# The FFN of an attention, LSTM and FFN kernel: quantized values written as bytes of f16 cells, maxima by one transposition, products shared six and six

## The chip, the core and the metric

One NeuronCore of one Trainium2 chip runs the whole kernel in one launch. The metric is the time of one execution on the device in microseconds (us); lower is better. The engines are named as the profile names them: PE (TensorE matmuls), PEld (its weight loads), DVE (VectorE), ACT (ScalarE), POOL (GpSimd), SP (the queue of the loads and stores).

## What is computed

The input is 16 sequences of 128 tokens with 128 features. The output is `x1 + ffn(lstm(x1))`, where `x1 = x + attention(modulated x)`. Only the FFN is touched by the change; its reference, shortened, is:

```
def act_fake_quant(x, clip_factor):            # one scale for the whole tensor
    scale = sigmoid(clip_factor) * max(abs(x)) / 127
    return clip(round(x / scale), -128, 127) * scale
def weight_fake_quant(w):                      # one scale per row
    scale = max(abs(w), axis=1) / 127
    return clip(round(w / scale), -128, 127) * scale
xq = act_fake_quant(x, clip_x)                 # x: 2048 tokens x 128
h = silu(xq @ wq_gate.T) * (xq @ wq_up.T)      # 352 hidden columns
hq = act_fake_quant(h, clip_down)
out = hq @ wq_down.T
```

The maximum over all of `x` must be known before the first value of `xq` can be made, and the maximum over all of `h` before the first value of `hq`.

## The kernel before

Features lie on the 128 partitions and tokens along the free axis. The order of work on each engine is written out by hand, and semaphores join the engines. After the loads, the modulation and the first of four attention blocks, the kernel runs the 128 steps of the LSTM one after the other. Each step is a chain of PE (12 small matmuls, L1380), ACT (tanh of the gates, L989), DVE (L1905, L1908), ACT (tanh of the cell, L994) and DVE (L1917, the new hidden value in f16). The other three attention blocks, the preparation of the FFN weights and the maxima of the hidden values (`hid_max`, L1925) are cut into pieces that each step's `side`, `side_a` and `side_b` put into the gaps. PE also gets matmuls of zeros (`FILLER`, L1445), a number per step, after its side work and ahead of the next step's matmuls.

The FFN follows the last step. `TOK` = 2048 tokens are cut into `NQUAD` = 4 quads of 512 (`QUAD`), and the 352 hidden columns into `IC` = 3 chunks of 128, 128 and 96, worked in the `ORDER` 2, 0, 1 (the one of 96 first). A unit is one quad and one chunk; there are twelve.

1. The largest |x|: DVE reduces the last piece of the hidden values (L1925) and all pieces (L1941). PE turns the column of 128 maxima into one row (L1468), DVE reduces that row on one partition (L1936), and PE spreads the result to all partitions by a matmul with a row of ones (L1470). DVE makes the scale and its reciprocal (L1938, L1939).
2. `xq` by quads: ACT multiplies and adds `MAGIC` = 1.5 * 2^23, which rounds to an integer (L1003); DVE clips (L1951); DVE subtracts `MAGIC` and writes bf16 (L1953).
3. Per unit, PE makes gate and up (two matmuls, L1486) in a pair of PSUM banks, of which there are three. For chunks 2 and 0 ACT does the silu (L1014) and copies up (L1016), and POOL multiplies the two (L636). For chunk 1 ACT does the silu (L1021) and DVE multiplies, reading up from PSUM (L1972). DVE takes the largest |h| of each unit (L1963).
4. The largest |h| as in 1 (L1980, L1468, L1936, L1470, L1938, L1939).
5. `hq` in eight pieces (`PIECES_H`: three of the first quad, the two middle quads whole, three of the last): ACT (L1026), DVE clips (L1985), POOL subtracts `MAGIC` (L644), but for one middle quad, where DVE does (L1988).
6. Down: three matmuls per quad (L1498) sum in one bank; DVE scales and adds `x1` (L1992); SP stores the quad (L522).

## Time and profile before

| | us |
|---|---|
| median of three runs | 325.02 |
| the runs | 322.17, 325.23, 325.02 |
| the profiled execution | 323.77 |
| its span, first to last instruction | 322.0 |
| around the span | 1.77 |
| first step of the LSTM (first L1905) | 53.86 |
| last hidden value, then the FFN (L1919) | 284.44 |
| end of the last L1992 | 318.66 |

Times in the rows count from the start of the span. The FFN takes from 284.44 to the end, 37.6 us of 322.0; what lies ahead of it is nearly all LSTM. The mean granted TensorE clock was 0.916 of full speed. Matmuls are pipelined: the time of a merged row runs from the first start to the last modelled end, and the distance of two starts tells the rate.

### The profile page before, as it was taken

To read this page: it belongs to the slowest core of one execution; us is meant where nothing else is said; L and a number is where in the kernel's file an instruction comes from. 1 tells how busy PE (TensorE), PEld (TensorE's weight loads), DVE (VectorE), ACT (ScalarE), POOL (GpSimd) and SP (SyncE) were. 2 spreads that over 40 slices of the span, in tenths; PEclk is the share of its full clock that TensorE was granted. 3 is DMA by queue.
4 is the path that set the end of the run, shared out by engine and by line. 5 is a ranking of instruction groups with operands and counts; after the bars stand their busy time and mean duration, and the time that the engine had idled before them with its cause. 6 is when DMAs were issued, how large, how long until landed. Compare 5 with 4: busy or idle time off the path is not lost.

```text
span 322.0 us, 9371 instructions
## 1 busy us (share of the span) xinstructions
PE 261.6 (81%) x3555; PEld 159.8 (50%) x3556; DVE 227.1 (71%) x1085; ACT 182.2 (57%) x560; POOL 46.9 (15%) x95
## 2 busy tenths in 40 slices
PE   6878878998889989999898999887878777746243
PEld 2445654885565656666555666654443444421100
DVE  4877974678677778887578887656665655467775
ACT  7556954565667876756644675563244232269480
POOL 6713330000002000000200000010000000007533
PEclk9999969599799899999879999999799999998755
DMA  4700000000000000000000000000000000000003
GB/s 106 191 1 5 3 0 0 3 4 2 3 3 2 2 3 2 3 3 2 2 0 3 2 3 3 2 2 2 1 2 1 2 3 0 2 0 1 0 0 130
DMA packets 3772, 4.04 MB, mean 13 GB/s; under 512 B 1168, under 2 KB 2448, under 8 KB 3728
## 3 DMA queue, kind: packets, MB, share of 16 engines
q1 hardware_dynamic: 3360, 3.28, 3.7%
q8 instruction: 28, 0.46, 0.6%
q10 hardware_dynamic: 368, 0.16, 0.2%
q14 instruction: 16, 0.13, 0.1%
...
## 4 chain that ended last, share of the span: by engine, by line
PE 38%; DVE 33%; ACT 17%; issue 7%; POOL 2%; DVEq 0%; ACTq 0%; POOLq 0%
PE bank L1380 18%; ACT tanh_c L994 7%; DVE prod L1905 6%; DVE h_hi L1917 6%; DVE gates_sb L1908 5%; ACT gates_sb L989 5%; PE bank L1445 4%; DVE neg_max L1688 3%; PE bank L1282 2%; PE bank L1224 2%; DVE h_ffn L1985 2%; ACT xT_sb L1014 2%; PE bank L1093 1%; PE bank L1289 1%; ACT xT_sb L1016 1%
## 5 line engine op out<-in xcount | busy, mean ns | idle before, releaser
L1445 PE MATMUL bank<-ident_b,zero_w 128*128 128x512 bf16 x217 | 66.8, 399 | 0.0
L989 ACT ACTIVATE gates_sb<-bank 128x64 f32<-128x64 f32 x128 | 28.6, 223 | 62.7 <-PE bank L1380 59.8
L1380 PEld LDWEIGHTS bank<-h_hi,wh_hi 128*128 128x128 f16 x508 | 22.6, 98 | 76.3 <-DVE h_hi L1917 72.6
L1380 PE MATMUL bank<-h_hi,wh_hi 128*128 128x16 f16 x508 | 33.0, 173 | 27.2 <-DVE h_hi L1917 24.9
L1905 DVE SCALAR_TENSOR_TENSOR prod<-gates_sb 128x32 f32<-128x32 f32 x128 | 24.6, 192 | 35.7 <-ACT gates_sb L989 31.1
L994 ACT ACTIVATE tanh_c<-gates_sb 128x16 f32<-128x16 f32 x128 | 27.6, 216 | 39.0 <-DVE gates_sb L1908 35.6
L1917 DVE TENSOR_TENSOR h_hi<-o_scaled,tanh_c 128x16 f16<-128x16 f32 x128 | 22.5, 176 | 23.5 <-ACT tanh_c L994 22.3
L1380 PE MATMUL bank<-h_lo,wh_hi 128*128 128x16 f16 x508 | 32.8, 173 | 0.0
L1380 PE MATMUL bank<-h_hi,wh_lo 128*128 128x16 f16 x508 | 31.1, 169 | 0.0
L781 ACT ACTIVATE probs<-bank,gain_max 128x512 f32<-128x512 f32 (+1 forms) x44 | 29.1, 669 | 0.1
L1688 DVE TENSOR_REDUCE neg_max<-bank 128x4 f32<-128x384 f32 (+3 forms) x44 | 27.8, 637 | 0.9 <-PE bank L1114 0.9
L1282 PE MATMUL bank<-x1T,wx_sb 128*128 128x128 f32 x128 | 26.4, 311 | 0.0
L1921 DVE TENSOR_TENSOR h_lo<-hidden,h_hi 128x16 f16<-128x16 f32 x128 | 22.4, 175 | 4.4
L1908 DVE SCALAR_TENSOR_TENSOR gates_sb<-prod 128x16 f32<-128x16 f32 x128 | 22.4, 175 | 4.4
L1445 PEld LDWEIGHTS bank<-ident_b,zero_w 128*128 128x128 bf16 x217 | 18.4, 99 | 13.1 <-issue 4.8
L1380 PEld LDWEIGHTS bank<-h_lo,wh_hi 128*128 128x128 f16 x508 | 21.3, 97 | 3.1
L1910 DVE TENSOR_SCALAR o_scaled<-gates_sb 128x16 f32<-128x16 f32 x128 | 21.8, 170 | 0.0
L1380 PEld LDWEIGHTS bank<-h_hi,wh_lo 128*128 128x128 f16 x508 | 21.8, 96 | 0.0
L1919 DVE TENSOR_TENSOR hidden<-o_scaled,tanh_c 128x16 f32<-128x16 f32 x128 | 21.6, 169 | 0.0
L636 POOL TENSOR_TENSOR h_ffn<-xT_sb 96x512 f32<-96x512 f32 (+1 forms) x8 | 10.0, 1265 | 74.3 <-ACT xT_sb L1016 74.3
L1282 PEld LDWEIGHTS bank<-x1T,wx_sb 128*128 128x128 f32 x128 | 18.6, 196 | 3.8 <-issue 3.5
L1289 PE MATMUL bank<-zero_w 128*128 128x512 bf16 x65 | 18.6, 436 | 1.2 <-DVE one L1744 1.2
...
## 6 DMA issues: line engine op xcount, KB each, us to landing
...
ffn_nat<-w_gate SPq DMA_DIRECT2D x1, 128.0 KB, 3.7
ffn_nat<-w_up SPq DMA_DIRECT2D x1, 128.0 KB, 3.5
...
```

The source lines that it names most:

```text
L781: A.activation(probs[0:keys, n % 2, g, :], bank[COL_BANKS[k][g]][0:keys, :], ACT.Exp, scale=gain_max[0:keys, 2:3]).then_inc(probs_ready, 1)
L989: A.activation(gates_sb[:, now, 0:GATES * B], bank[(t // BANK_STEPS) % 2][:, slot:slot + GATES * B], ACT.Tanh, scale=scale).then_inc(gates ...
L994: A.activation(tanh_c[:, :], gates_sb[:, nxt, GATES * B:], ACT.Tanh, scale=0.5).then_inc(tanh_done, 1)
L1282: return E.matmul(out, wx_sb[:, g * P:(g + 1) * P], x1T[:, chunk * BANK_STEPS:(chunk + 1) * BANK_STEPS, :], start=False, stop=False, skip_ ...
L1289: E.matmul(bank[dst][:, :], zero_w[:, :], zero_w[:, :].unsqueeze(1).broadcast_to([P, 4, P]), start=not keep, stop=not keep, skip_group_che ...
L1380: ins = E.matmul(bank[dst][:, col:col + B], w[:, g * P:(g + 1) * P], h[:, part, :], start=False, stop=True, skip_group_check=True)
L1445: E.matmul(bank[1 - ((t + 1) // BANK_STEPS) % 2][:, :], zero_w[:, :], ident_b[:, :].unsqueeze(1).broadcast_to([P, 4, P]), start=False, sto ...
L1688: V.tensor_reduce(neg_max[:, per * u:per * (u + 1), g], bank[ROW_BANKS[k][g]][:, 0:per * keys].rearrange("p (b k) -> p b k", b=per), AX.X, ...
L1905: V.scalar_tensor_tensor(out=prod[:, :], in0=G[:, now, 0:2 * B], scalar=1.0, in1=G[:, now, 3 * B:5 * B], op0=ALU.add, op1=ALU.mult).then_i ...
L1908: V.scalar_tensor_tensor(out=G[:, nxt, 4 * B:5 * B], in0=prod[:, B:2 * B], scalar=0.5, in1=prod[:, 0:B], op0=ALU.mult, op1=ALU.add).then_i ...
L1917: V.tensor_tensor(h_hi[:, now, :], o_scaled[:, :], tanh_c[:, :], ALU.mult).then_inc(hidden_hi, 1)
L1921: V.tensor_tensor(h_lo[:, now, :], hs, h_hi[:, now, :], ALU.subtract).then_inc(hidden_lo, 1)
```

## The change

- Rounding, clipping and the change of type become one operation. `xq` and `hq` are f16. Their cells are filled once with the f16 value 1024 (0x6400; two cells as one f32 word, `cells_1`) by eight ACT copies of 512 words in steps 106 to 113. Later one operation multiplies, adds 128 and writes an unsigned byte into the low byte of each cell, so that the cell reads 1024 + 128 + q.
- What the 1152 (`CELL_ZERO`) adds to each product is taken off again: for gate by a bias of the silu (`gu_bias`, from row sums `fsum` of the weights, made on DVE in steps 113 to 115); for up and down by a matmul of the same weights with a column of -1152 (`take_off`), one per unit ahead of its gate and up, and twelve ahead of the down matmuls. `fq` and `fqT` become f16.
- `xq`: quad 1 on ACT, the other three on DVE. `hq`: five units on ACT, three on DVE, four on POOL.
- The maxima: the last piece of hidden values is reduced in step 126, without the last step's 16 columns; after the last step one reduction takes those 16 and the rest's maximum. PE transposes the column of maxima spread to 128 columns, so that all partitions get the row at once, and DVE reduces it on all partitions. The sigmoid's last two operations move to step 126.
- Products: units 0, 1, 3, 4, 6 and 9 on DVE, the other six on POOL. There are four bank pairs in place of three.
- PE gets two matmuls of zeros behind the first transposition; `FILLER` loses four matmuls in steps 4 to 6 (1, 1, 2 become 0, 0, 0).

The core of the diff:

```
-        POOLED = IC - 1
-        PIECES_H = [(0, slice(k, k + 1)) for k in range(IC)] + [(c, slice(0, IC)) for c in range(1, NQUAD - 1)] + [
-            (NQUAD - 1, slice(k, k + 1)) for k in range(IC)]
-        ON_DVE = IC
+        HALVES = tuple((c, k) for c in range(NQUAD) for k in ORDER)
+        BY_POOL = tuple(n for n, who in enumerate("DDPDDPDPPDPP") if who == "P")
+        GATE_BANKS = (2, 4, 6, 0)
+        X_ACT = (1,)
+        Q_ACT = ((0, 1), (1, 1), (2, 1), (2, 0), (3, 1))
+        Q_DVE = ((0, 0), (1, 0), (3, 0))
+        Q_POOL = ((0, 2), (1, 2), (2, 2), (3, 2))
...
-            0, 0, 2, 0, 1, 1, 2, 1, 1, 1, 2, 0, 0, 2, 2, 0, 2, 1, 0, 0, 0, 0, 0, 2, 3, 3, 1, 0, 3, 0, 1, 0,
+            0, 0, 2, 0, 0, 0, 0, 1, 1, 1, 2, 0, 0, 2, 2, 0, 2, 1, 0, 0, 0, 0, 0, 2, 3, 3, 1, 0, 3, 0, 1, 0,
...
-            for n, (c, ks) in enumerate(PIECES_H):
-                if n == ON_DVE:
-                    continue
-                gp.wait_ge(hclip, n + 1)
-                G.tensor_scalar(hq[:, ks, tok], h_ffn[:, ks, tok], 1.0, -MAGIC, ALU.mult, ALU.add).then_inc(hq_ready, 1)
+            gp.wait_ge(xscales, 2)
+            for c, k in Q_POOL:
+                G.tensor_scalar(hq_bytes[0:rows, k, tok], h_ffn[0:rows, k, tok], xscale[0:rows, 5:6], 128.0,
+                                ALU.mult, ALU.add).then_inc(hq_pool, 1)
...
+                if CELLS_AT <= t < CELLS_AT + 8:
+                    A.activation(dst[:, at:at + 512], cells_1[:, :].broadcast_to([P, 512]), ACT.Copy).then_inc(cells_set, 1)
...
-                E.transpose(bank[0][0:1, 0:P], amax[:, 4 * n:4 * n + 1], ident_f[:, :]).then_inc(amax_row, 1)
-                pe.wait_ge(amax_one, n + 1)
-                E.matmul(bank[1][:, 0:1], ones_row[:, :], amax[0:1, 4 * n + 1:4 * n + 2], start=True,
-                         stop=True).then_inc(amax_all, 1)
+                E.transpose(bank[1][:, 0:P], amax[:, 4 * n:4 * n + 1].broadcast_to([P, P]), ident_f[:, :]).then_inc(amax_all, 1)
+
+            def take_off(dst, rows, w, ks):
+                for i, k in enumerate(ks):
+                    depth = P if w < 2 else unit_rows(k)
+                    E.matmul(bank[dst][0:rows, :], fqT[0:depth, w, k, 0:rows], minus_cell[0:depth, :].broadcast_to([depth, QUAD]),
+                             start=(i == 0), stop=False, skip_group_check=True)
...
+            for n in range(3):
+                up_ahead(n)
+            for n, (c, k) in enumerate(HALVES):
...
+                if n >= 3:
+                    up_ahead(n)
+                for m in range(2):
+                    ins = E.matmul(bank[gate + m][0:rows, :], fqT[:, m, k, 0:rows], xq[:, c * QUAD:(c + 1) * QUAD],
+                                   start=(m == 0), stop=True, skip_group_check=True)
...
             spread_max(1)
             for c in range(NQUAD):
+                take_off(OUT_BANKS[c], P, 2, range(IC))
+            for c in range(NQUAD):
+                for who, done in ((Q_DVE, hq_dve), (Q_ACT, hq_act), (Q_POOL, hq_pool)):
...
+            quantize(0)
+            quantize(1)
+            then(V.tensor_scalar(xscale[:, 2:3], fscale[:, 2, 0:1], xscale[:, 4:5], None, ALU.mult))
+            finish(0)
+            finish(1)
+            quantize(2)
+            finish(2)
+            finish(3)
```

The order of PE behind the last step's matmuls, before: the two steps of the spread maximum, then the units of the first two quads.

```order
L1468 MATMUL bank<-ident_f,amax 1x128 [waits amax_part]
L1470 MATMUL bank<-amax,ones_row 128x1 [waits amax_one]
L1486 MATMUL bank<-xq,fqT 96x512 [waits xq_ready,fqT_ready]
L1486 MATMUL bank<-xq,fqT 96x512
L1486 MATMUL bank<-xq,fqT 128x512 x4
L1486 MATMUL bank<-xq,fqT 96x512 [waits up_done,silu_done,xq_ready]
L1486 MATMUL bank<-xq,fqT 96x512
```

The same place now; L1503 is the transposition, L1534 the zeros, L1508 `take_off`, L1550 gate and up.

```order
L1503 MATMUL bank<-ident_f,amax 128x128 [waits amax_part,preact]
L1534 MATMUL bank<-zero_w 128x512 x2
L1508 MATMUL bank<-minus_cell,fqT 96x512 [waits fqT_ready,off_ready]
L1508 MATMUL bank<-minus_cell,fqT 128x512 x2
L1550 MATMUL bank<-xq,fqT 96x512 [waits xq_dve]
L1550 MATMUL bank<-xq,fqT 96x512
L1550 MATMUL bank<-xq,fqT 128x512 x4
L1508 MATMUL bank<-minus_cell,fqT 96x512 [waits xscales,amax_all,xq_act]
L1550 MATMUL bank<-xq,fqT 96x512 x2
L1508 MATMUL bank<-minus_cell,fqT 128x512 [waits h_done,silu_done]
```

One matmul in place of two makes the spread maximum, and five matmuls stand between it and the first gate; from the fourth unit on a take-off stands ahead of each unit, and it is the one that waits for its bank pair.

ACT in the FFN, before, from the dummy silu that loads the table to the first quad's last silu:

```order
L999 ACTIVATE silu_g<-clip_sb 128x2
L1003 ACTIVATE hidden<-hidden,xscale 128x512 [waits xscales]
L1003 ACTIVATE hidden<-hidden,xscale 128x512 x3
L1014 ACTIVATE xT_sb<-bank,gu_scale 96x512 [waits gateup,gu_scales]
L1016 ACTIVATE xT_sb<-bank,gu_scale 96x512
L1014 ACTIVATE xT_sb<-bank,gu_scale 128x512 [waits gateup]
L1016 ACTIVATE xT_sb<-bank,gu_scale 128x512
L1021 ACTIVATE silu_g<-bank,gu_scale 128x512 [waits gateup]
```

The same place now (L1055 is the silu of a unit of DVE, L1047 and L1049 the silu and the copy of a unit of POOL):

```order
L1032 ACTIVATE amax<-clip_sb 128x2
L1037 ACTIVATE xq<-hidden,xscale 128x512 [waits cells_set,xscales]
L1055 ACTIVATE silu_g<-bank,gu_bias,gu_scale 96x512 [waits gateup,gu_scales]
L1055 ACTIVATE silu_g<-bank,gu_bias,gu_scale 128x512 [waits gateup]
L1047 ACTIVATE xT_sb<-bank,gu_bias,gu_scale 128x512 [waits gateup]
L1049 ACTIVATE xT_sb<-bank,gu_scale 128x512
```

Three of ACT's four operations on `x` are gone, a quad costs 4 or 5 operations in place of 5, and each silu reads a second operand per partition, `gu_bias`.

DVE at the end, before, from the second maximum's reduction:

```order
L1980 TENSOR_REDUCE amax<-h_max 128x1 [waits hmaxed]
L1936 TENSOR_REDUCE amax<-bank 1x1 [waits amax_row]
L1938 TENSOR_SCALAR xscale<-bank,sig 128x1 [waits amax_all]
L1939 RECIPROCAL xscale<-xscale 128x1 [waits dve]
L1985 TENSOR_SCALAR h_ffn<-h_ffn 128x512 [waits hrounded] x3
L1985 TENSOR_SCALAR h_ffn<-h_ffn 128x3x512 [waits hrounded]
L1988 TENSOR_SCALAR mods<-h_ffn 128x3x512 [waits hclip]
L1985 TENSOR_SCALAR h_ffn<-h_ffn 128x3x512 [waits hrounded]
L1985 TENSOR_SCALAR h_ffn<-h_ffn 128x512 [waits hrounded] x3
L1989 TENSOR_SCALAR xscale<-fscale,xscale 128x1
L1992 SCALAR_TENSOR_TENSOR probs<-bank,xscale,x1T 128x512 [waits down_psum,dve]
L1992 SCALAR_TENSOR_TENSOR probs<-bank,xscale,x1T 128x512 [waits down_psum] x3
```

The same place now (L2084 quantizes, L2089 finishes a quad):

```order
L2076 TENSOR_REDUCE amax<-h_max 128x1 [waits hmaxed]
L2019 TENSOR_REDUCE amax<-bank 128x1 [waits amax_all]
L2020 TENSOR_SCALAR xscale<-amax,sig 128x1 [waits dve]
L2021 RECIPROCAL xscale<-xscale 128x1 [waits dve]
L2084 TENSOR_SCALAR mods<-h_ffn,xscale 128x512 [waits xscales]
L2084 TENSOR_SCALAR mods<-h_ffn,xscale 128x512
L2095 TENSOR_SCALAR xscale<-fscale,xscale 128x1
L2089 SCALAR_TENSOR_TENSOR probs<-bank,xscale,x1T 128x512 [waits down_psum,dve]
L2089 SCALAR_TENSOR_TENSOR probs<-bank,xscale,x1T 128x512 [waits down_psum]
L2084 TENSOR_SCALAR mods<-h_ffn,xscale 128x512
L2089 SCALAR_TENSOR_TENSOR probs<-bank,xscale,x1T 128x512 [waits down_psum] x2
```

DVE's nine operations on `h` become three, and the third now stands between the finishing of the second and third quad.

## Rows read from the trace of the kernel before

**Rows 1.** The page, chain that ended last, shares of the span by engine.

```profile
PE 38%; DVE 33%; ACT 17%; issue 7%; POOL 2%; DVEq 0%; ACTq 0%; POOLq 0%
```

**Rows 2.** Timeline of the FFN: start, us, engine, line, operation, [idle before, releaser].

```profile
284.74 0.28 DVE L1925 TENSOR_REDUCE hid_max<-hidden 128x1 f32<-128x128 f32 x1
...
285.27 0.27 PE L1468 MATMUL bank<-ident_f,amax 128*1 128x128 f32 x1 [1.02 <-DVE amax L1941]
...
286.41 0.22 DVE L1938 TENSOR_SCALAR xscale<-bank,sig 128x1 f32<-128x1 f32 x1 [0.47 <-PE bank L1470]
286.66 0.16 DVE L1939 RECIPROCAL xscale<-xscale 128x1 f32<-128x1 f32 x1
...
288.65 1.06 PE L1486 MATMUL bank<-xq,fqT 128*96 128x512 bf16 x2 [2.28 <-DVE xq L1953]
...
289.80 0.68 ACT L1014 ACTIVATE xT_sb<-bank,gu_scale 96x512 f32<-96x512 f32 x1 [0.39 <-PE bank L1486]
...
300.63 0.76 ACT L1021 ACTIVATE silu_g<-bank,gu_scale 128x512 f32<-128x512 f32 x1
...
303.99 0.17 DVE L1980 TENSOR_REDUCE amax<-h_max 128x1 f32<-128x12 f32 x1
...
306.02 6.72 ACT L1026 ACTIVATE h_ffn<-h_ffn,xscale 128x512 f32<-128x512 f32 x8 [4.63 <-DVE xscale L1939]
...
315.93 2.73 DVE L1992 SCALAR_TENSOR_TENSOR probs<-bank,xscale,x1T 128x512 f32<-128x512 f32 x4
```

**Rows 3.** Windows of the FFN: busy us (and count) per engine, PEclk third from the end.

```profile
291.00:292.00 1.00, 1.00 (x3) 0.23 (x2) 0.00 (x0) 1.00 (x3) 0.86 (x1) 0.58 0.00 0
...
299.00:300.00 1.00, 0.55 (x2) 0.13 (x2) 1.00 (x3) 1.00 (x3) 0.62 (x2) 1.00 0.00 0
...
302.00:303.00 1.00, 0.00 (x0) 0.00 (x0) 1.00 (x3) 0.00 (x0) 0.24 (x1) 0.54 0.00 0
```

**Rows 4.** Groups by form, 284 to 322: busy us, mean ns of one.

```profile
L636 POOL TENSOR_TENSOR h_ffn<-xT_sb 128x512 f32<-128x512 f32 x4 | 5.1, 1266 | 0.0
L1963 DVE TENSOR_REDUCE h_max<-h_ffn 128x1 f32<-128x512 f32 x8 | 5.1, 672 | 0.0
...
L644 POOL TENSOR_SCALAR mods<-h_ffn 128x512 bf16<-128x512 f32 x6 | 4.0, 687 | 5.4 <-DVE h_ffn L1985 5.4
...
L1972 DVE SCALAR_TENSOR_TENSOR h_ffn<-bank,gu_scale,silu_g 128x512 f32<-128x512 f32 x4 | 3.0, 752 | 3.0 <-ACT silu_g L1021 3.0
...
L1951 DVE TENSOR_SCALAR hidden<-hidden 128x512 f32<-128x512 f32 x4 | 1.7, 422 | 0.5 <-ACT hidden L1003 0.5
```

**Rows 5.** Timeline of PE and DVE around the fillers of steps 4 to 6.

```profile
66.03 0.38 PE L1445 MATMUL bank<-ident_b,zero_w 128*128 128x512 bf16 x1
66.25 0.25 PE L1380 MATMUL bank<-h_hi,wh_hi 128*128 128x16 f16 x4
...
69.85 0.17 DVE L1917 TENSOR_TENSOR h_hi<-o_scaled,tanh_c 128x16 f16<-128x16 f32 x1
...
70.38 0.25 PE L1380 MATMUL bank<-h_hi,wh_hi 128*128 128x16 f16 x4
```

**Rows 6.** Timeline of side work in late LSTM steps, on ACT and on DVE.

```profile
231.87 0.55 DVE L1883 TENSOR_REDUCE fmax<-ffn_nat 128x3 f32<-128x384 f32 x1
232.56 0.19 DVE L1905 SCALAR_TENSOR_TENSOR prod<-gates_sb 128x32 f32<-128x32 f32 x1
...
261.31 0.79 ACT L971 ACTIVATE fqT<-bank 128x768 bf16<-128x768 bf16 x1
262.25 0.22 ACT L989 ACTIVATE gates_sb<-bank 128x64 f32<-128x64 f32 x1 [0.16 <-PE bank L1380]
```

**Rows 7.** Groups by form of ACT, whole span: one operand per partition and none.

```profile
L781 ACT ACTIVATE probs<-bank,gain_max 128x512 f32<-128x512 f32 x28 | 18.5, 671 | 0.1
...
L772 ACT ACTIVATE h_ffn<-bank 128x512 f16<-128x512 f32 x13 | 7.6, 581 | 1.3 <-PE bank L1128 1.3
```

**Rows 8.** Groups by form of POOL, whole span: its slowest operation.

```profile
L575 POOL TENSOR_TENSOR demod<-demod,minus_half 128x16 f32<-128x16 f32 x1 | 3.1, 3088 | 2.0 <-DVE demod L1764 2.0
```

314 lines of the change are left out of this document (192 added, 122 removed).

## The prediction, made before the changed kernel had run

> **What bounds the kernel now.** I read the chain that ended last first, then the timeline of the FFN, its windows for the granted clock, the groups by form, and at last the side work in the LSTM. The chain gives PE 38%, DVE 33%, ACT 17% [rows 1]: no engine bounds the kernel, a hand-over does. In the LSTM that is one step after another; in the FFN it is two barriers (the maximum of x, the maximum of h) and three stages around them. So I price the FFN by the times at which its stages hand over, before and after [rows 2]: the first maximum goes to PE at 285.27, the first gate matmul starts at 288.65, ACT's first silu at 289.80, ACT's last one at 300.63, the second maximum is known to DVE at 303.99, quantizing starts at 306.02, the first quad is finished from 315.93 on and the fourth ends at 318.66. The reader should see three long stretches: 4.5 us from the maximum to the first silu, 14.2 us of units, 12.6 us from the scale to the last finished quad.
>
> TensorE's clock matters too. It was at half (1.2 GHz) for the first gate matmuls and came back in the window 291 to 292 (mean 0.58), after 3 us in which PE ran matmuls without a break; with PE busy for only 0.55 of a us it stayed full at 299 to 300; it fell in 302 to 303, some 2 us after the last gate matmul, and was not seen full again [rows 3]. A matmul of 512 columns takes 0.43 us at half (512 / 1.2 GHz; the two of 288.65 took 1.06 with their latency [rows 2]) and 0.22 at full (66.03 to 66.25 [rows 5]).
>
> **The change part by part.** All times below are those of the profiled execution, without the gain in the LSTM, which comes last.
>
> *From the last hidden value to PE.* The reduction of 128 columns (0.28) leaves the path; a short one takes the place of L1941. The transposition then starts at 284.99 in place of 285.27. The second trip through PE goes, and with it the 0.47 that DVE sat idle ahead of L1938 [rows 2]. Loading 128 columns of weights in place of one I put at 0.1; no row here has that form on the path, and I bound it by 0 and 0.3. The reciprocal, at its end 286.82 before, ends at 286.82 - 0.28 - 0.47 + 0.10 = 286.17. Moving the sigmoid and the last piece's reduction to step 126 costs nothing: 0.28 and three short operations fill the gap ahead of L1905, which took 0.55 for L1883 without delay [rows 6].
>
> *Quantizing x.* Three operations on two engines become one. L1951 took 0.422 [rows 4], so the first quad is ready at 286.17 + 0.04 + 0.42 = 286.63, and with 0.15 for the hand-over PE starts at 286.78, against 288.65. No row writes bytes. The nearest rows are 0.42 (same shape, f32 out) and 0.67 for one element per cycle (L1963); below nothing I exclude, since the elements read are the same. I take 0.42. The Trainium skill, "VectorE: DVE Perf Modes", section "The perf-mode tier table", gives a `tensor_scalar` from f32 in SBUF two elements per cycle, as L1951's 0.42 shows beside L1963's 0.67; whether bytes with gaps keep that, no run here shows. By 0.67 the sum below would be 0.25 worse here and once more at the third h piece of DVE.
> PE's five matmuls ahead of the first gate (two zeros, three take-offs) run from 285.5 and take 5 x 0.22 = 1.1 at full clock: done at 286.6, in time. No row reads one column 512 times as a moving operand, as the take-offs do; the nearest is L1445, 128 columns read four times, at the full rate. I take its 0.22; the other bound, 0.43, costs what half clock costs in the first two rivals. At half they would take 2.15 and end at 287.6; that is the first rival.
>
> *First silu.* Two matmuls at full and their latency take 0.6; meanwhile DVE makes `gu_scale` and `gu_bias` in three short operations, about 0.2 each with their waits. Both give 287.45, against 289.80: 2.35 gained so far.
>
> *The units.* ACT ran its 20 operations from 289.80 to 300.63 without a gap: 10.83 / 19 = 0.57 apart [rows 2]. Now there are 18: six units cost one, six cost two. The last starts at 287.45 + 17 x 0.57 = 297.14 and ends 0.76 later, 297.90. Each of the twelve silus has a second operand per partition. L781 with one takes 0.671, L772 with none 0.581 [rows 7]: 0.09 for one, in duration; whether it shows in the distance of starts no row tells. Bounds 0 and 12 x 0.09 = 1.08; I take the middle, 0.54: 298.44. The Trainium skill speaks against the change here: "ScalarE: Activation LUTs", section "What ACT_TABLE_LOAD costs", lets each [128,1] pointer operand add about 93 ns. The trace agrees in duration; by that rule in full the sum is 0.5 us worse, without it 0.5 better.
> The last unit is POOL's: 1.27 for the product [rows 4] and 0.07 for the hand-over give 299.78, one reduction of 0.67 and hand-overs 300.5, the second maximum, against 303.99. DVE has 6 products (0.75) and 12 reductions (0.60 apart) in 11.7 at most; from its first silu at 288.2 that ends at 299.9, so DVE is late by no more than POOL. PE has 33 matmuls behind 286.8: 7.3 us at full, well covered. POOL's six products take 7.6 and are covered as well. What else is queued: from unit 4 on each take-off waits for the silu and the product four units back, and gate stands behind it in PE's queue; with four pairs of banks where three were, that wait reaches farther back.
>
> *Second maximum to scale.* 303.99 to 306.02 is 2.03. The second trip goes here too, at the half clock; I take the same 0.47 and add 0.1: 1.66. Quantizing h starts at 302.16, against 306.02.
>
> *The tail.* Down no longer waits for three engines in turn: ACT makes five pieces in 5 x 0.67 (L781), POOL four in 4 x 0.69 [rows 4 and 7], both done by 305.6. PE is the late one. Its twelve take-offs start behind the transposition at 301.3. PE has been idle since about 296, so they begin at half, as in the rows; I let the clock return after 3.4 us (the 3 us of rows 3 and a little): 8 x 0.43 + 4 x 0.22 = 4.3, until 305.6. Three down matmuls at full and their latency: 306.4. Then DVE finishes quads 0 and 1 (0.66 apart, as the 2.73 of four shows), quantizes its third piece (0.45, at 307.7), PE does the last three matmuls (0.65 and 0.35 for hand-overs) at 308.2 to 309.2, and the last quad ends 0.75 later: 309.95, against 318.66. The store behind it is the same.
>
> *In the LSTM.* Four fillers go. In step 4 the filler at 66.03 held the next matmuls until 66.25, 0.22; the one in step 5 is alike. In the third case the hidden value was there at 70.02 and the matmuls came at 70.38: 0.31 beyond the usual 0.05. Together 0.75 [rows 5]. Eight ACT copies of 512 words fit where one of 768 took 0.79 and left 0.16 idle ahead of the next tanh; two reductions of 384 on DVE fit where L1883 did [rows 6]. If that cover were gone, each would delay a step by at most its own 0.6.
>
> *Sum.* 318.66 - 309.95 = 8.71 in the FFN and 0.75 in the LSTM, 9.46 of the profiled 323.77: 314.3. The median of the runs is 1.25 above the profiled execution and the runs spread over 3.06, so I move halfway to the median: **315.0 us**.
>
> **The rivals.**
> *Half clock through the units.* PE's activity between 284 and 287 is thin, and the clock might fall as it did at 288. Then 33 matmuls take 33 x 0.43 = 14.2 from 287.6, PE becomes the bound, the last unit's matmuls end at 301.8, and silu, copy, product and reduction (0.6 + 0.7 + 1.3 + 0.8) give the second maximum at 305.2, 4.7 later than forecast: 319.7. For it: the half clock seen at 288.65. Against it: before, PE ran nothing but the spread maximum for 4 us ahead of that, now it has the transposition, five matmuls and nine more without a pause, and the clock held with PE half busy [rows 3].
> *Half clock to the end.* If the take-offs do not bring the clock back, they take 5.2 in place of 4.3, and six down matmuls on the path 0.21 more each with the latency: 2.7 in all, 317.7. For it: the trace before ended at half. Against it: twelve matmuls without a break are longer than the 3 us that sufficed at 288.6.
> *Slower than before.* POOL's byte operation is the one that nothing bounds from above: L644 to bf16 took 0.69, but the power of L575 took 3.09 for 16 elements [rows 8]. The fourth piece is ready at 302.2 + 4p and the last quad ends 1.8 later (matmul, hand-overs, finishing). That meets the old end, with the LSTM's 0.75 in hand, when p = (318.66 + 0.75 - 304.0) / 4 = 3.9 us; from there the kernel is slower, and at p = 5 by 4.6: 329 us.
> *The change does not do what it says.* The bytes could cost DVE and ACT more than the operations they replace: with 0.67 on DVE and 1.27 (L636) on POOL the sum loses 0.5 and POOL, done at 307.3, still is not late. So this ends within the forecast's range.
>
> **How the numbers follow.** Forecast 0.60; half clock to the end 0.23; half clock through the units 0.11; slower 0.04; 0.02 for what I have not seen. The forecast's own range is 312.5 to 317 (the 0.54 of the silus, 0.5 of the byte writes, 1.25 of the median, and 1.8 if the clock is full for all take-offs, 12 x 0.22 in place of 4.3). Taking in the second case at 317.7 and most of the third at 319.7, the range is 311.8 to 320.3. A change by 1% (3.25 us) is about what a measurement of this kernel can tell from no change: faster than 321.8 are the forecast, the second case and nearly all of the third, 0.92; within 1% 0.04; slower 0.04.
>
> **What would show it.** In the profile after: the transposition 0.3 earlier behind the last hidden value, the first gate matmul about 1.9 earlier and ACT's first silu about 2.3; ACT's operations still 0.57 to 0.66 apart without gaps; the second maximum about 3.5 earlier than 303.99 on the same scale; twelve take-offs of which the first take 0.43 and the last 0.22; the finishing of the first quad right behind the first three down matmuls. It is wrong if the PEclk row shows half between 285 and 297, if take-offs ahead of gate hold ACT, or if POOL's byte pieces take over 1.5 us each, which is where they become the last to arrive.

## The result and the profile after

The changed kernel took **314.79 us** (median of 4 runs, 311.15 to 317.81) beside 325.12 for the kernel before (4 runs, 322.17 to 325.25): ratio 0.961, 95% interval 0.952 to 0.971 (here and below, intervals leave out runs more than 1.5% above the fastest of their kernel). Timed again (the last experiment) it had a median of 315.63 in 6 runs beside 323.13 for the kernel before in 11: ratio 0.979, 0.974 to 0.984. The prediction was 315.0.

The profiled execution is the slowest of the four: 317.81, a span of 316.0, a mean clock of 0.933. Its span is 6.0 shorter than the span of before, but its FFN, from the last hidden value to the end, took 28.69 (287.31 to 316.0) where it took 37.56: 8.87 shorter. The rest of the kernel was 2.87 longer. So I compare by distances from the last hidden value, and come back to the rest of the kernel below.

The timeline of the changed kernel's FFN (start, us, engine, line, operation, then the idle time before it and what ended it) answers [rows 2]:

```profile
287.31 0.17 DVE L2001 TENSOR_TENSOR hidden<-o_scaled,tanh_c 128x16 f32<-128x16 f32 x1
...
287.91 0.29 PE L1503 MATMUL bank<-ident_f,amax 128*128 128x128 f32 x1 [0.79 <-DVE amax L2025]
...
288.81 0.16 DVE L2021 RECIPROCAL xscale<-xscale 128x1 f32<-128x1 f32 x1
...
289.01 0.49 DVE L2032 TENSOR_SCALAR xq<-hidden,xscale 128x512 uint8<-128x512 f32 x1
...
289.56 1.50 PE L1550 MATMUL bank<-xq,fqT 128*96 128x512 f16 x6 [0.27 <-DVE xq L2032]
...
290.29 1.44 ACT L1055 ACTIVATE silu_g<-bank,gu_bias,gu_scale 96x512 f32<-96x512 f32 x2 [0.55 <-PE bank L1550]
...
300.45 0.82 ACT L1047 ACTIVATE xT_sb<-bank,gu_bias,gu_scale 128x512 f32<-128x512 f32 x1
301.11 0.73 ACT L1049 ACTIVATE xT_sb<-bank,gu_scale 128x512 f32<-128x512 f32 x1
...
303.94 0.17 DVE L2076 TENSOR_REDUCE amax<-h_max 128x1 f32<-128x12 f32 x1
304.25 0.39 PE L1503 MATMUL bank<-ident_f,amax 128*128 128x128 f32 x1 [5.13 <-DVE amax L2076]
304.44 4.39 PE L1508 MATMUL bank<-minus_cell,fqT 128*128 128x512 f16 x12
...
305.45 3.17 ACT L1061 ACTIVATE mods<-h_ffn,xscale 128x512 uint8<-128x512 f32 x5 [3.61 <-DVE xscale L2021]
305.45 1.33 DVE L2084 TENSOR_SCALAR mods<-h_ffn,xscale 128x512 uint8<-128x512 f32 x2
305.52 3.15 POOL L667 TENSOR_SCALAR mods<-h_ffn,xscale 96x512 uint8<-96x512 f32 x4 [2.34 <-DVE xscale L2021]
...
309.58 0.75 DVE L2089 SCALAR_TENSOR_TENSOR probs<-bank,xscale,x1T 128x512 f32<-128x512 f32 x1 [2.69 <-PE bank L1565]
...
312.31 0.75 DVE L2089 SCALAR_TENSOR_TENSOR probs<-bank,xscale,x1T 128x512 f32<-128x512 f32 x1 [0.26 <-PE bank L1565]
```

The three stretches that the prediction read in [rows 2] have become 2.4 (4.5 before; 287.91 to 290.29), 13.7 (14.2; to 303.94) and 7.6 (12.6; 305.45 to 313.06). Where to look: on the tail's bracket "2.69 <-PE bank L1565" ahead of the first finish. The byte pieces on ACT, DVE and POOL are quick; DVE waits for PE, and PE spends 4.39 on the take-offs.

| us behind the last hidden value | before | predicted | after |
|---|---|---|---|
| transposition starts | 0.83 | 0.55 | 0.60 |
| reciprocal ends | 2.38 | 1.73 | 1.66 |
| first gate matmul | 4.21 | 2.34 | 2.25 |
| first silu | 5.36 | 3.01 | 2.98 |
| last operation of the units on ACT starts | 16.19 | 13.24 | 13.80 |
| second maximum | 19.55 | 16.06 | 16.63 |
| quantizing h starts | 21.58 | 17.72 | 18.14 |
| first quad's finish | 31.49 | 21.96 | 22.27 |
| last finish ends | 34.22 | 25.51 | 25.75 |
| end of the span | 37.56 | | 28.69 |

The windows of the changed kernel (busy us and count of PE, PEld, DVE, ACT, POOL; the granted clock stands third from the end) answer to [rows 3]:

```profile
290.00:291.00 1.00, 1.00 (x6) 0.52 (x5) 0.92 (x3) 0.71 (x2) 0.00 (x0) 1.00 0.03 8
...
303.00:304.00 1.00, 0.00 (x0) 0.00 (x0) 0.75 (x2) 0.00 (x0) 0.18 (x1) 1.00 0.00 0
304.00:305.00 1.00, 0.75 (x3) 0.45 (x4) 0.39 (x2) 0.00 (x0) 0.00 (x0) 0.66 0.00 0
306.00:307.00 1.00, 1.00 (x4) 0.30 (x3) 0.90 (x2) 1.00 (x3) 1.00 (x2) 0.50 0.00 0
308.00:309.00 1.00, 1.00 (x6) 0.48 (x5) 0.00 (x0) 0.62 (x2) 0.68 (x2) 1.00 0.00 0
```

The clock is full through all the units, where before it was at half when they began. PE idles 5.13 ahead of the second transposition, the clock falls just ahead of the first take-off (0.66 is the mean of the window in which it falls), and it is full again for the down matmuls. The groups by form give what one operation took, beside [rows 4] and [rows 7]:

```profile
L1047 ACT ACTIVATE xT_sb<-bank,gu_bias,gu_scale 128x512 f32<-128x512 f32 x6 | 4.8, 796 | 0.0
...
L1049 ACT ACTIVATE xT_sb<-bank,gu_scale 128x512 f32<-128x512 f32 x6 | 4.3, 709 | 0.0
L1061 ACT ACTIVATE mods<-h_ffn,xscale 128x512 uint8<-128x512 f32 x5 | 3.2, 712 | 3.6 <-DVE xscale L2021 3.6
L667 POOL TENSOR_SCALAR mods<-h_ffn,xscale 96x512 uint8<-96x512 f32 x4 | 3.2, 805 | 2.3 <-DVE xscale L2021 2.3
...
L2084 DVE TENSOR_SCALAR mods<-h_ffn,xscale 128x512 uint8<-128x512 f32 x3 | 1.8, 632 | 0.0
...
L2032 DVE TENSOR_SCALAR xq<-hidden,xscale 128x512 uint8<-128x512 f32 x3 | 1.4, 487 | 0.1
```

### The profile page after: what moved, and what is told of

Its sections match the earlier page's. It is cut to its first block, busy times and chain, and to the rows that moved or that the text cites. A ratio compares the mean times of both kernels' runs of the same rounds, so it can differ in the third digit from the quotient of the medians.

```text
span 316.0 us, 9409 instructions
## 1 busy us (share of the span) xinstructions
PE 264.5 (84%) x3574; PEld 163.1 (52%) x3574; DVE 222.0 (70%) x1083; ACT 180.8 (57%) x560; POOL 42.0 (13%) x90
## 4 chain that ended last, share of the span: by engine, by line
PE 41%; DVE 32%; ACT 17%; issue 7%; DMA 1%; POOL 1%; ACTq 0%; DVEq 0%
PE bank L1415 18%; ACT tanh_c L1027 7%; DVE prod L1987 6%; DVE h_hi L1999 6%; ACT gates_sb L1022 6%; DVE gates_sb L1990 6%; PE bank L1480 4%; DVE neg_max L1755 3%; PE bank L1317 3%; PE bank L1324 2%; PE bank L1128 1%; PE bank L1508 1%; DMA w_nat<-w_qkv 1%; PE bank L1259 1%; PE bank L1145 1%
## 5 line engine op out<-in xcount | busy, mean ns | idle before, releaser
L1480 PE MATMUL bank<-ident_b,zero_w 128*128 128x512 bf16 x213 | 65.4, 400 | 0.0
L1022 ACT ACTIVATE gates_sb<-bank 128x64 f32<-128x64 f32 x128 | 28.7, 224 | 61.0 <-PE bank L1415 58.2
L1999 DVE TENSOR_TENSOR h_hi<-o_scaled,tanh_c 128x16 f16<-128x16 f32 x128 | 22.4, 175 | 23.7 <-ACT tanh_c L1027 22.4
L1317 PE MATMUL bank<-x1T,wx_sb 128*128 128x128 f32 x128 | 27.7, 323 | 0.0
L1317 PEld LDWEIGHTS bank<-x1T,wx_sb 128*128 128x128 f32 x128 | 19.6, 206 | 4.3 <-issue 4.1
L2001 DVE TENSOR_TENSOR hidden<-o_scaled,tanh_c 128x16 f32<-128x16 f32 x128 | 21.5, 168 | 0.1
L1324 PE MATMUL bank<-zero_w 128*128 128x512 bf16 x65 | 19.4, 453 | 1.2 <-DVE one L1811 1.2
L577 POOL CAST m_stack<-neg_max 128x16 f16<-128x16 f32 (+1 forms) x10 | 2.7, 269 | 115.9 <-DVE neg_max L1755 115.9
```

What stands on the lines that cost most here:

```text
L1022: A.activation(gates_sb[:, now, 0:GATES * B], bank[(t // BANK_STEPS) % 2][:, slot:slot + GATES * B], ACT.Tanh, scale=scale).then_inc(gates ...
L1317: return E.matmul(out, wx_sb[:, g * P:(g + 1) * P], x1T[:, chunk * BANK_STEPS:(chunk + 1) * BANK_STEPS, :], start=False, stop=False, skip_ ...
L1324: E.matmul(bank[dst][:, :], zero_w[:, :], zero_w[:, :].unsqueeze(1).broadcast_to([P, 4, P]), start=not keep, stop=not keep, skip_group_che ...
L1480: E.matmul(bank[1 - ((t + 1) // BANK_STEPS) % 2][:, :], zero_w[:, :], ident_b[:, :].unsqueeze(1).broadcast_to([P, 4, P]), start=False, sto ...
L1999: V.tensor_tensor(h_hi[:, now, :], o_scaled[:, :], tanh_c[:, :], ALU.mult).then_inc(hidden_hi, 1)
```

## The experiments

All lengths below are from the last hidden value to the end of the span, 28.69 in the changed kernel, if nothing else is said, and each is read from one profiled execution. Up to the second maximum such readings repeat: three executions with the FFN of the changed kernel (the first profile, the one with the fillers back, the one taken once more) have it at 16.63, 16.61 and 16.64. The length does not: it was 28.69, 28.57 and 29.24, with take-offs of 4.39, 4.21 and 4.85, as the clock fell and came back at different times. A difference of some 0.6 in the length alone therefore says little; the steps ahead of it decide. The theory that the runs test: the first two waits (the second trip through PE and the chain of three operations) are gone, ACT sets the length of the units, and the twelve take-offs at half clock set the start of the tail's finishes.

### The take-offs earlier

```
+            for c in range(NQUAD):
+                pe.wait_ge(silu_done, NQUAD * (IC - 1) + c + 1)
+                take_off(OUT_BANKS[c], P, 2, range(IC))
...
             spread_max(1)
-            for c in range(NQUAD):
-                take_off(OUT_BANKS[c], P, 2, range(IC))
```

> The twelve take-offs of the down product are issued behind the last gate/up matmul, each bank's three as soon as the silu that reads that bank is done, and so ahead of the second transposition. All distances are from the start of the last step's hidden value; in the changed kernel the first quad's finish stands at 22.27, the last one's end at 25.75, the end of the span at 28.69. Theory (the take-offs, 4.39 us behind the transposition, end last in the tail): the first down matmuls then wait for the byte pieces alone, the first finish starts near 19.8, and the order on VectorE (finish, finish, third piece, finish, finish: 4 x 0.75 + 0.6) sets the end: last finish ends near 23.2, the span near 26.1, 2.5 shorter. Rival A (the byte pieces end last anyway: 5 on ScalarE in 3.2 us, 4 on GpSimd in 3.2): the last quad can start at 21.4 at the earliest, gain of 2.5 as well, but the waits ahead of the finishes then end on ScalarE's or GpSimd's byte op, not on VectorE's own order. Rival B (the take-offs are what brings the clock back up; without them the down matmuls run at half clock, 0.43 each): gain of 1.5 or less.

Measured: 27.14, so 1.55 shorter, between the theory's 2.5 and just above rival B's mark of 1.5 (5 runs, median 314.97, ratio 0.976, 0.970 to 0.983: the whole time does not tell it from the changed kernel). The timeline of this run:

```profile
298.75 3.08 PE L1565 MATMUL bank<-mods,fqT 128*128 128x512 f16 x7 [1.36 <-DVE mods L2084]
...
300.32 0.75 DVE L2089 SCALAR_TENSOR_TENSOR probs<-bank,xscale,x1T 128x512 f32<-128x512 f32 x1 [0.67 <-PE bank L1565]
...
301.53 0.75 DVE L2089 SCALAR_TENSOR_TENSOR probs<-bank,xscale,x1T 128x512 f32<-128x512 f32 x1 [0.46 <-PE bank L1565]
302.19 0.48 DVE L2084 TENSOR_SCALAR mods<-h_ffn,xscale 128x512 uint8<-128x512 f32 x1
```

The first finish stands at 20.16, 2.1 earlier, so the take-offs were what it waited for. The rest of the 2.5 went as rival B has it: the down matmuls ran at 0.43 each (windows 299 to 301 at 0.50), and DVE waited for them again behind the first finish. The run with the clock kept up and the take-offs early, below, shows the same from the other side.

### No bias in the silus

```
-  ... ACT.Silu, scale=gu_scale[0:rows, 0, k:k + 1], bias=gu_bias[0:rows, 0, k:k + 1])
+  ... ACT.Silu, scale=gu_scale[0:rows, 0, k:k + 1])
```

> The silus lose their bias operand; the 128 + 1024 that each cell of x carries stay in the gate's sums, so this part of the computation is left out. Theory (a second pointer operand costs a silu 0.09 us of ScalarE, and ScalarE's 18 operations set the length of the units): the spacing of silus falls from 0.66 to 0.57 us, and the distance from the last hidden value to the second transposition falls by 12 x 0.09 = 1.1, from 16.6 to 15.5; the span's end from 28.7 to 27.6. Rival (the spacing of 0.66 belongs to Silu with its read of a PSUM bank, or the products of VectorE and GpSimd are the bound): spacing or length stay, change under 0.3.

This kernel leaves out taking the offset off gate. Measured: the last ACT operation of the units starts at 12.69 instead of 13.80, 1.11 earlier, and the second maximum at 15.61, 1.02 earlier. Operations on ACT start 0.57 apart throughout, where silus stood 0.66 ahead of the next (300.45 to 301.11 above). Groups by form of ACT in this run, without the bias:

```profile
L1047 ACT ACTIVATE xT_sb<-bank,gu_scale 128x512 f32<-128x512 f32 x6 | 4.3, 714 | 0.0
L1054 ACT ACTIVATE silu_g<-bank,gu_scale 96x512 f32<-96x512 f32 x4 | 2.8, 702 | 0.6 <-PE bank L1548 0.6
```

The theory holds for the units. Half of the gain was lost again in the tail: the length is 28.13, 0.56 shorter, because the clock came back no earlier than in the changed kernel (20.3 and 20.4 behind the last hidden value, by the windows), so that take-offs which start 1.0 earlier run longer at half: 4.82 for the twelve.

### The gate's offset by a matmul

```
-                take_off(GATE_BANKS[n % 4] + 1, unit_rows(k), 1, (k,))
+                for m in range(2):
+                    take_off(GATE_BANKS[n % 4] + m, unit_rows(k), m, (k,))
...
-  ... ACT.Silu, scale=gu_scale[0:rows, 0, k:k + 1], bias=gu_bias[0:rows, 0, k:k + 1])
+  ... ACT.Silu, scale=gu_scale[0:rows, 0, k:k + 1])
```

> The gate's offset is taken off by a matmul, as that of up is, in place of the silu's bias; one small operation on VectorE ahead of the first silu goes too. All values stay as they must. Theory (as for the run without bias): ScalarE gains 12 x 0.09 = 1.1 us; TensorE has 4 matmuls a unit, 0.86 us, just what ScalarE then needs for a unit on the mean (18 x 0.57 / 12 = 0.86), so that part is lost again: length from the last hidden value to the end 28.7 - 0.7 = 28.0, between 27.6 and 28.4. Rival (TensorE becomes the bound: the four matmuls of a unit wait for a free bank and then take 0.9 us with the weight loads, and six instead of three take-offs stand ahead of the first gate matmul): length 28.7 to 30, ScalarE's waits in the units end on TensorE.

Measured: 28.07, in the middle of the theory's range (4 runs, median 312.61, ratio 0.963, 0.955 to 0.972). The first gate matmul comes 0.23 later (2.48), the last ACT operation at 13.12, the second maximum at 16.00. TensorE is not the bound: ACT's operations start 0.57 to 0.59 apart, but for one distance of 0.79. The steps carry this reading; the 0.62 in the length alone would not.

### The second trip put back

```
-                E.transpose(bank[1][:, 0:P], amax[:, 4 * n:4 * n + 1].broadcast_to([P, P]), ...).then_inc(amax_all, 1)
+                E.transpose(bank[0][0:1, 0:P], amax[:, 4 * n:4 * n + 1], ...).then_inc(amax_row, 1)
+                pe.wait_ge(amax_one, n + 1)
+                E.matmul(bank[1][:, 0:1], ones_row[:, :], amax[0:1, 4 * n + 1:4 * n + 2], ...).then_inc(amax_all, 1)
```

> The maximum over partitions as the kernel before has it: one column transposed to a row, its maximum, and a second matmul that spreads it; all else as changed. Theory (the working of the prediction: the second trip costs 0.37 to 0.47 us for each of two maxima): from the last hidden value to the first silu 2.98 + 0.4 = 3.4, second maximum to scale 1.66 + 0.4, end of the span 28.7 + 0.8 = 29.5. Rival: the take-offs, the zero matmuls and the weight loads that TensorE holds ahead of the first gate matmul come behind the second trip now, on TensorE's one queue, so that the first maximum costs 0.4 + 0.3 or more: 29.9 or over. A second rival: the wider transposition and the reduction over 128 columns on all partitions cost what the trip saved: under 0.3 in all.

Measured: 31.18, 2.49 longer: over the rival's 29.9. At the first maximum the price is just 0.40 (first silu 3.38). At the second one it is more, and the timeline shows why:

```profile
302.36 0.37 PE L1505 MATMUL bank<-ident_f,amax 128*1 128x128 f32 x1 [5.13 <-DVE amax L2082]
302.77 0.28 DVE L2024 TENSOR_REDUCE amax<-bank 1x1 f32<-1x128 f32 x1 [0.55 <-PE bank L1505]
...
303.72 0.22 DVE L2026 TENSOR_SCALAR xscale<-bank,sig 128x1 f32<-128x1 f32 x1 [0.67 <-PE bank L1507]
...
309.74 0.75 DVE L2095 SCALAR_TENSOR_TENSOR probs<-bank,xscale,x1T 128x512 f32<-128x512 f32 x1 [4.12 <-PE bank L1570]
```

The second maximum to the reciprocal's start went from 1.31 to 1.92 (0.61). The take-offs, queued on PE behind the second trip, begin at 18.60 instead of 17.13, all run at half clock, and the first down matmul comes at 23.69 instead of 21.36; DVE waits 4.12 for it, so the 0.61 is hidden behind PE. The 2.49 are 0.40 from the first maximum, 1.07 by which the take-offs start later behind the second one, and 0.91 because all twelve run at half clock (5.30 in place of 4.39); the rest, 0.1, is in the hand-overs. The clock came back at 23.9 here, and part of the 0.91 may be this execution's: beside the other two executions of the changed FFN (28.57, 29.24) the price is 1.9 to 2.6. The rival named the right mechanism at the wrong maximum: ahead of the first gate matmul PE's queue had time to spare.

### The fillers, put back and left out alone

In the changed kernel (in the kernel before, the reverse alone):

```
-            0, 0, 2, 0, 0, 0, 0, 1, ...
+            0, 0, 2, 0, 1, 1, 2, 1, ...
```

> The changed kernel with the four filler matmuls of steps 4 to 6 put back. Theory (each filler in these steps lengthens a step, about 0.14 us a filler, and nothing else of the change touches the LSTM): the step spacings behind the slow fourth and fifth go from 1.83, 1.97, 1.81 back to 2.05, 2.18, 1.95 as in the kernel before; the whole 0.6 us longer than the changed kernel, which the spread of the whole time (311 to 318) hides; the distance from the last hidden value to the end stays 28.7. Rival (the missing fillers are what lets the clock fall at other places in the LSTM, and so what spread the times of the changed kernel over 311 to 318, where those of the kernel before lay in 322 to 326): with them back the times lie within 3.5 us of each other again.

> The kernel before with the four filler matmuls of steps 4 to 6 left out and nothing else. Theory: spacings of steps 6 to 8 of 1.83, 1.97, 1.81 in place of 2.05, 2.18, 1.95, the whole 0.6 us shorter, ratio 0.998, not to be told from no change. Rival (they carry the clock of the LSTM): median 2 us or more from that of the kernel before, or a spread of more than 6 us.

Measured: the spacings of steps 6 to 8 are 2.05, 2.18, 1.95 with the fillers and 1.83, 1.97, 1.81 without, in both kernels and in every profile, to 0.01: 0.22 + 0.21 + 0.14 = 0.57. Three starts that bound the last two of these spacings, first with the fillers back, then in the changed kernel:

```profile
65.62 0.19 DVE L1987 SCALAR_TENSOR_TENSOR prod<-gates_sb 128x32 f32<-128x32 f32 x1 [0.30 <-ACT gates_sb L1022]
67.80 0.19 DVE L1987 SCALAR_TENSOR_TENSOR prod<-gates_sb 128x32 f32<-128x32 f32 x1 [0.43 <-ACT gates_sb L1022]
69.75 0.19 DVE L1987 SCALAR_TENSOR_TENSOR prod<-gates_sb 128x32 f32<-128x32 f32 x1 [0.20 <-ACT gates_sb L1022]
...
65.56 0.19 DVE L1987 SCALAR_TENSOR_TENSOR prod<-gates_sb 128x32 f32<-128x32 f32 x1
67.53 0.19 DVE L1987 SCALAR_TENSOR_TENSOR prod<-gates_sb 128x32 f32<-128x32 f32 x1 [0.21 <-ACT gates_sb L1022]
69.34 0.19 DVE L1987 SCALAR_TENSOR_TENSOR prod<-gates_sb 128x32 f32<-128x32 f32 x1
```

The length with the fillers back is 28.57, without them in the kernel before 37.19 (37.56 with them). In the whole time neither shows: the changed kernel with fillers had a median of 314.22 (6 runs), the kernel before without them 322.43 (12 runs) beside 323.75, ratio 0.9985, 0.994 to 1.003. Both rivals' marks on the spread were met by the letter (2.6 us with the fillers back, 6.2 without them in the kernel before), but the kernel before, fillers and all, spread over 9.1 in the 17 runs beside these, and the changed kernel without them over 2.3 in the last experiment. So the spread does not go with the fillers.

### h quantized in three steps again

```
-                A.activation(hq_bytes[0:rows, k, tok], ..., scale=xscale[0:rows, 5:6], bias=128.0).then_inc(hq_act, 1)
+                A.activation(h_ffn[:, ks, tok], ..., scale=xscale[:, 5:6], bias=MAGIC).then_inc(hrounded, 1)
...
+                V.tensor_scalar(h_ffn[:, ks, tok], ..., ALU.min, ALU.max).then_inc(hclip, 1)
...
+                G.tensor_scalar(hq[:, ks, tok], ..., 1.0, -MAGIC, ALU.mult, ALU.add).then_inc(hq_ready, 1)
```

> h is quantized as in the kernel before (round on ScalarE, limit on VectorE, take away the constant on GpSimd; pieces of one block or a whole quad), so no take-offs ahead of the down product; x, the maxima and the split of the products stay as changed. Theory (the stretch from the second scale to the end of the last finish took 12.6 us in the kernel before and takes 7.6 in the changed one, and what lies ahead of it doesn't bear on it): last finish ends at 18.1 + 12.6 = 30.7 behind the last hidden value instead of 25.75, the span at 33.7; the byte operation on h is worth 5.0 of the 8.9 us. Rival (the take-offs, 4.4 us, eat most of what the byte operation saves, and the old chain did as well once the second scale comes early): under 2 us longer. Rival B (the old chain runs at half clock without the take-offs and loses more): 36 or more.

Measured: 34.21, the last finish ends at 30.87: 5.1 later than in the changed kernel (5.5 in the span). The chain of three hands each piece on through ACT, DVE and POOL, and no quad is finished before DVE has limited the last piece:

```profile
307.43 1.23 DVE L2095 TENSOR_SCALAR mods<-h_ffn 128x1536 f16<-128x1536 f32 x1
...
311.50 1.46 PE L1568 MATMUL bank<-mods,fqT 128*128 128x512 f16 x3 [1.33 <-POOL mods L672]
...
312.63 2.73 DVE L2085 SCALAR_TENSOR_TENSOR probs<-bank,xscale,x1T 128x512 f32<-128x512 f32 x4
```

The theory holds: the byte operation on h is worth 5.1, even though it brings twelve more matmuls that cost 4.39. That is the price of the whole arrangement, with the pieces' sharing among the engines and DVE's order, which the edit sets back as well; and without the take-offs the clock stayed at half from 16.9 on, past the last finish.

### The products eight and four again

```
-        BY_POOL = tuple(n for n, who in enumerate("DDPDDPDPPDPP") if who == "P")
+        BY_POOL = tuple(n for n, who in enumerate("DPPDPPDPPDPP") if who == "P")
```

> The products split as before: eight on GpSimd, four on VectorE (the first of each quad), all else as changed. Theory (ScalarE sets the units' length; a product on GpSimd needs a copy of up on ScalarE, 0.57 us): two more copies, the last of ScalarE's operations starts 1.1 later, at 14.9, the second maximum at 17.7, the end at 29.8. Rival A (GpSimd becomes the bound: eight products of 1.27 are 10.2 us in one chain behind the first copy): the last product ends 1.6 us or more later, end at 30.3 or more, and ScalarE waits for GpSimd in the units. Rival B (VectorE is the bound with six products, so that ScalarE's extra copies cost nothing): under 0.4.

DVE's products and reductions are ordered for the new split as well; that part of the edit is not shown. Measured: last ACT operation 14.94, second maximum 17.78, length 29.80, where the theory had 14.9, 17.7 and 29.8. The six-and-six split is worth 1.1, all of it on ACT: its last start moved by 1.14, the second maximum by 1.15, and POOL still stood idle 0.64 ahead of each pair of products, waiting for ACT.

### The clock kept up

```
+            pe.wait_ge(up_done, BY_POOL.index(8) + 1)
+            for _ in range(21):
+                E.matmul(bank[3][:, :], zero_w[:, :], ...)
             pe.wait_ge(silu_done, NQUAD * IC)
```

> The changed kernel with 21 matmuls of zeros behind the last gate/up pair, into a bank that nobody reads any more, so that TensorE does not idle for the 5.1 us ahead of the second transposition. Theory (TensorE idles there, the granted clock then falls to half at 304.3, and the twelve take-offs run at 0.38 to 0.43 us each for that reason): the clock stays full, the twelve take 12 x 0.22 = 2.6 us instead of 4.39, the first finish starts 1.7 earlier, at 20.6 behind the last hidden value, and the end moves from 28.7 to 27.0. Rival A (the clock falls in spite of them): take-offs 4.3 or more, end 28.6 to 28.9. Rival B (GpSimd's and ScalarE's byte pieces, done at 21.36 and 21.31, end last as soon as the take-offs are quicker): take-offs 2.6, but the first finish not ahead of 21.4, end 27.8 or more.

Measured: 27.06, the first finish at 20.59. The timeline, with nothing else changed:

```profile
302.16 0.29 PE L1503 MATMUL bank<-ident_f,amax 128*128 128x128 f32 x1 [0.58 <-DVE amax L2083]
302.29 2.77 PE L1508 MATMUL bank<-minus_cell,fqT 128*128 128x512 f16 x12
...
305.83 0.75 DVE L2096 SCALAR_TENSOR_TENSOR probs<-bank,xscale,x1T 128x512 f32<-128x512 f32 x1 [1.11 <-PE bank L1572]
```

The take-offs take 2.77 instead of 4.39, 1.62 less, and all of it arrives at the end: 28.69 - 27.06 = 1.63. The tail was bound by them, and 1.6 of their time was the half clock.

### The improvements together

On top of the first run, with `keep_going` for the matmuls of zeros; the second of the two also has the gate's offset by a matmul (there 9 zeros in place of 8):

```
+            keep_going(8)
             spread_max(1)
+            keep_going(6)
...
+            quantize(2)
             finish(0)
             finish(1)
-            quantize(2)
```

> The take-offs ahead of the second transposition as in the first run, with 8 matmuls of zeros between them and the transposition and 6 behind it, and VectorE's third byte piece ahead of its first two finishes. Theory (in the first run the down matmuls fell to half clock, 0.43 each, and the first two finishes waited 0.67 and 0.46 for them; the third byte piece of VectorE then stood in the way): at full clock the finishes follow each other on VectorE from 20.0 on, the last ends near 23.2, the end at 26.1 against 27.14 in the first run. Rival (the clock falls all the same, or the zeros hold up the second transposition by a matmul): end 27 or more.

> The run before with the gate's offset also taken off by a matmul, not by the silu's bias. Theory (the gains add: 0.6 from the units as in the third run, 2.6 from the tail): from the last hidden value to the end 25.5, so 3.2 less than the changed kernel, median near 311.5 and ratio to the kernel before near 0.962 or lower. Rival (with the units shorter GpSimd's last products end last and give back the 0.6): 26.1.

Measured: 26.15 (4 runs, median 311.69, ratio 0.961, 0.952 to 0.969) and 25.66 (6 runs, median 311.39, ratio 0.961, 0.957 to 0.966). In the former:

```profile
301.79 3.33 PE L1572 MATMUL bank<-mods,fqT 128*128 128x512 f16 x12
...
302.72 0.69 DVE L2091 TENSOR_SCALAR mods<-h_ffn,xscale 128x512 uint8<-128x512 f32 x1
303.33 2.71 DVE L2096 SCALAR_TENSOR_TENSOR probs<-bank,xscale,x1T 128x512 f32<-128x512 f32 x4
```

DVE no longer waits for PE: its own order sets the end. Both theories met their lengths within 0.2. In the FFN both versions beat both kernels, by 2.5 and 3.0 against the changed one. Their medians are some 3 to 4 us lower than the changed kernel's, but its two ratios (0.961 and, below, 0.979) lie as far apart as that, so the whole time does not order them safely.

### The changed kernel once more

> The changed kernel itself, unchanged, profiled and timed once more. Theory (its times spread over 311 to 318 because stretches at half clock fall differently into the LSTM in each execution, not because anything in the FFN varies): from the last hidden value to the end 28.7 again within 0.2; the LSTM, first to last step, 228 to 234 us, longer the more time it spends at half clock; times again spread over more than 4 us. Rival (the first profile, 317.81, was a mishap, and the kernel's times lie close together near 312): a spread under 3 us, median at 312 or lower.

Measured: 6 runs from 313.96 to 316.30, median 315.63, ratio 0.979, 0.974 to 0.984. Each side missed something: the spread is 2.3, not over 4, the LSTM is 227.4, just under 228, and the length is 29.24, not 28.7 within 0.2; the rival's spread came, but not its median of 312 or lower. All steps up to the second maximum stand where they stood (16.64), but the clock fell 14.6 behind the last hidden value instead of 17.0 and came back at 21.4 instead of 20.4, and the take-offs took 4.85 (windows of this execution):

```profile
299.00:300.00 1.00, 0.00 (x0) 0.00 (x0) 0.94 (x3) 0.80 (x2) 1.00 (x2) 0.93 0.00 0
306.00:307.00 1.00, 1.00 (x5) 0.34 (x4) 0.00 (x0) 0.64 (x2) 0.69 (x2) 0.66 0.00 0
```

The rest of the time lies in the LSTM and ahead of it. "At half" is the time at half clock between the first and the last step (twice the granted clock's shortfall, added up in windows of 1 us); the FFN follows the last hidden value.

| kernel | first step | LSTM | at half in it | last hidden value | FFN to the end |
|---|---|---|---|---|---|
| before | 53.86 | 229.80 | 23.9 | 284.44 | 37.56 |
| before without the fillers | 57.19 | 227.24 | 10.2 | 285.21 | 37.19 |
| changed | 52.63 | 233.90 | 30.7 | 287.31 | 28.69 |
| changed, once more | 57.05 | 227.44 | 10.2 | 285.26 | 29.24 |
| take-offs early | 51.25 | 228.14 | 13.6 | 280.16 | 27.14 |
| products eight and four | 52.44 | 228.28 | 10.2 | 281.50 | 29.80 |
| h in three steps | 51.19 | 232.53 | 27.3 | 284.49 | 34.21 |
| all improvements | 52.98 | 233.89 | 30.7 | 287.64 | 25.66 |

The LSTM of the changed kernel took 227.4 to 233.9, the longer the more of it was at half clock, whatever the FFN behind it. Step by step, the two profiles of the changed kernel itself differ by more than 0.12 us in steps 4, 5, 17, 43 to 47, 58, 59, 66 to 70 and 99 alone, and all of these were at half clock, in whole or in part, in one of the two profiles or in both; the differences are 0.2 to 1.1 a step, so it counts which steps are hit. The kernel before shows this too: 23.9 us at half made its LSTM 2.0 longer, beside the 0.57 of the fillers, than 10.2 us did without them, while 27.3 made that of the changed kernel 5.1 longer than 10.2 did. The stretch ahead of the first step varies by 6 us as well (51.19 to 57.19); the two profiles with 57 had 10.2 us at half clock between 44 and 54, those with 51 had none there. These two stretches are where the time of one kernel varies from execution to execution, by some 6 us each; its FFN varied by 0.7.

## Why the prediction was right, point by point

- *From the last hidden value to PE, quantizing x, first silu.* The path was right, and each hand-over to 0.1: first silu at 2.98, forecast 3.01. The byte operation took 0.487, between the bounds 0.42 and 0.67, 0.07 above the one taken; the reciprocal, 0.07 earlier than forecast, made up for it. The five matmuls ahead of the first gate were in time at full clock. No run undoes this part alone, so its 2.4 us rest on the two timelines.
- *The units.* The mechanism (ACT's 18 operations without a gap) was right, the size of one term was not: the silus' second operand was put at the middle of 0 and 1.08, 0.54, and costs the whole. With it the silus start 0.66 apart, without it 0.57, and taking it away gave 1.11 on the last start. This is the 0.56 by which the units and the second maximum are later than forecast. By "ScalarE: Activation LUTs" of the Trainium skill, section "What ACT_TABLE_LOAD costs", each such pointer adds about 93 ns; the trace agrees, also in the distance of starts (0.66 with it, 0.57 without), which I had left open.
- *Second maximum to scale.* 1.51 measured, 1.66 taken: 0.15 better, though off the path, since the first finish waits for PE and not for the scale. The worth of the one transposition was put at 0.37 per maximum; it is 0.40 at the first, but about 2 at the second, because the take-offs queue on PE behind it. The sum did not suffer, since it had put the take-offs behind the one transposition.
- *The tail.* Twelve take-offs 4.39, forecast 4.3, with the clock back before the down matmuls; the first finish 22.27, forecast 21.96. The 0.31 is the 0.57 from the units, less 0.30 because the take-offs start 0.50 behind the second maximum where 0.80 was taken, plus 0.09 for the take-offs, less 0.05 at the hand-over. That the take-offs came so near is partly luck: the clock fell 0.12 ahead of the first of them and came back 3.3 behind its start, where 3.4 was taken; in the second profile of the same kernel it came back 4.2 behind, and they took 4.85. ACT and POOL were never late: 0.71 and 0.80 per piece. POOL's byte operation, the slower rival, would have had to take 3.9.
- *The store.* Taken as unchanged, it was 0.4 shorter: from the last finish's end to the end of the span 3.34 before and 2.94 after. With four finishes in a row, in the run with h in three steps (3.34) and in that with the finishes in order (3.36), it is as long as before; with the third byte piece between the first two finishes and the others it is 2.94.
- *In the LSTM.* The fillers' term was mis-sized: 0.57 measured, 0.75 taken. The third gap was 0.14, not 0.31. And the side work was not quite free: step 113, in which ACT makes the seventh of its eight copies, takes 1.97 in every profile with the change's side work and 1.76 in both without it. DVE writes the hidden value there (L2001) 0.30 behind L1999 in place of 0.09 in the steps around it; why is open. The net gain is 0.36.
- *Sum and median.* FFN 8.47 to the end of the last finish against 8.71, and 8.87 with the store; with 0.36 net in the LSTM 9.23, where the sum had 9.46. That the total is this close is partly luck: the silus' 0.56 and the LSTM's 0.39 were missed one way, the take-offs' start and the store, 0.3 and 0.4, the other. The profiled pair differs by 5.96 all the same, since the LSTM of the second was 4.10 longer and lost more at half clock. The medians differ by 10.3 in the first timing and 7.5 in the second, on both sides of 9.23; so that 314.79 lies 0.2 from the forecast of 315.0 is luck too, on top of a sum that was right within 0.3. Undone one at a time, second trip, h and products come to 2.49 + 5.52 + 1.11 = 9.1, more than the 8.87 of the whole FFN and still without x, so the parts do not add. The second trip's price shows why: most of it is the take-offs that wait behind it, which the kernel with h in three steps does not have.
- *The rivals.* Half clock through the units did not occur: the clock is 1.00 from 285 to 304 in the profile. Whether the two matmuls of zeros are what held it is not shown, as no run leaves them out. Half clock to the end did not, either; the clock came back at 307.7, as the forecast had it. How near it came, the second profile of the changed kernel shows: there the clock came back 1.0 later, at a price of 0.5. (The 3 us "without a break" that the prediction read ahead of the clock's return in the kernel before have one gap of 0.22, at 289.70.)
